# Selective scan with routed experts on one core: ids and weights of a scatter written ahead of the state product

## The diff under test

GpSimd's order of work in the slots 0, 4, 8 and 12 of the batches from 2 on is changed. Before, the state product of the slot came first, then the ids and weights of the choice, then a wait for them, then two scatters. Now the ids and weights (with the wait for the scatters of the choice before, or for the rows, slots and reciprocals of the batch) come first, then the state product, then the wait for ids and weights and the two scatters. The advance of `idb` to the next batch moves along with the last choice. The last two batches' rows, scattered behind the stage, are left as they were.

```diff
+            def write_meta(b, p, k):
+
+                words = rows[:].bitcast(U32)[:, p]
+                if k == 0:
+                    pool.wait_ge(S["rows_ready"], b + 1)
+                    pool.wait_ge(S["slots_ready"], b + 1)
+                    pool.wait_ge(S["rc_ready"], b + 1)
+                    pool.sem_inc(S["passed"], 1)
+                    nc.gpsimd.tensor_copy(words[:, :, ID], idb[:]).then_inc(S["meta"], 1)
+                else:
+                    pool.wait_ge(S["sc_done"], b * 256 + 64 * k)
+                    pool.sem_inc(S["passed"], 1)
+                    nc.gpsimd.tensor_scalar(words[:, :, ID], words[:, :, ID], 1, None,
+                                            ALU.add).then_inc(S["meta"], 1)
+                nc.gpsimd.tensor_tensor(words[:, :, WEIGHT].bitcast(F32), ex[:, p, :, k],
+                                        rc[:, p], ALU.mult).then_inc(S["meta"], 1)
+                if k == TOPK - 1:
+                    pool.wait_ge(S["meta"], b * META + 2)
+                    pool.sem_inc(S["passed"], 1)
+                    nc.gpsimd.tensor_scalar(idb[:], idb[:], TOPK * L, None, ALU.add
+                                            ).then_inc(S["meta"], 1)
+
             def scatter(b, p, k, j):
-                words = rows[:].bitcast(U32)[:, p]
                 if j == 0:
-                    if k == 0:
-                        pool.wait_ge(S["rows_ready"], b + 1)
...
-                    pool.wait_ge(S["meta"], b * META + 2 * k + 2)
+                    pool.wait_ge(S["meta"], b * META + 2 * k + 2 + (k == TOPK - 1))
                     pool.sem_inc(S["passed"], 1)
-                    if k == TOPK - 1:
-                        nc.gpsimd.tensor_scalar(idb[:], idb[:], TOPK * L, None, ALU.add
-                                                ).then_inc(S["meta"], 1)
                 c = j * TOPK + k
                 nc.gpsimd.indirect_dma_start(
                     rows_d, bass.IndirectOffsetOnAxis(ap=slu[:, p, c:c + 1], axis=0),
-                    words[:, j, :], None).then_inc(S["sc_done"], 16)
-                if j == 0 and k == TOPK - 1:
-                    pool.wait_ge(S["meta"], (b + 1) * META)
-                    pool.sem_inc(S["passed"], 1)
+                    rows[:].bitcast(U32)[:, p, j, :], None).then_inc(S["sc_done"], 16)
...
             def batch(b, p):
                 for n in range(NS):
+                    if n % JT == 0 and not early(b, 2):
+                        write_meta(b - 2, p, n // JT)
                     scaled_state(b, n)
```

More of the change, by code:

```diff
@@ L794, in scatter @@
             def scatter(b, p, k, j):
-                words = rows[:].bitcast(U32)[:, p]
                 if j == 0:
-                    if k == 0:
-                        pool.wait_ge(S["rows_ready"], b + 1)
-                        pool.wait_ge(S["slots_ready"], b + 1)
-                        pool.wait_ge(S["rc_ready"], b + 1)
-                        pool.sem_inc(S["passed"], 1)
[L802 to L810, removed]
-                    pool.wait_ge(S["meta"], b * META + 2 * k + 2)
+                    pool.wait_ge(S["meta"], b * META + 2 * k + 2 + (k == TOPK - 1))
```

## The program it belongs to

```python
def _selective_scan(u, delta, A, B, C, D):
    deltaA = jnp.exp(jnp.einsum('bld,dn->bldn', delta, A))
    deltaBu = jnp.einsum('bld,bln,bld->bldn', delta, B, u)
    def step(h, inp):
        dA, dBu, Ct = inp
        h = dA * h + dBu
        y = jnp.einsum('bdn,bn->bd', h, Ct)
        return (h, y)
    ...
    return y + u * D
...
delta = jax.nn.softplus(dr @ dt_proj_w + dt_proj_b)
y = _selective_scan(xs, delta, A, Bm, Cm, D_param)
...
logits = x @ router_weight.T + router_bias
top_v, top_i = jax.lax.top_k(logits, TOP_K)          # TOP_K = 4
probs = jax.nn.softmax(top_v, axis=-1)
routing = jnp.zeros((t, E)).at[jnp.arange(t)[:, None], top_i].set(probs)
...                                                  # out_e: every expert's output
out = jnp.einsum('eth,te->th', out_e, routing)
```

## Baseline

| | before |
|---|---|
| median of 3 runs | 1735.1 us |
| the profiled execution's own time | 1731.26 us |
| its span | 1729.5 us |
| VectorE (DVE) busy | 1459.0 us, 84% |
| TensorE (PE) busy | 1444.7 us, 84% |
| GpSimd (POOL) busy | 1246.0 us, 72% |
| ScalarE (ACT) busy | 1061.4 us, 61% |
| state products on GpSimd (L759) | 256, 604.4 us |
| scans on VectorE (L937) | 256, 585.0 us |
| scatters on GpSimd (L817) | 224, 226.2 us |

### Its profile

The page is one execution under the profiler, slowest core; times in us unless marked ns, Lnnn a source line. Parts: engine busy times, 40 slices in busy tenths (PEclk is TensorE's granted clock), DMA queues, the critical chain, the costliest instruction groups (busy, mean ns, idle before and its releaser), DMA issues. The chain is left out here.

```text
span 1729.5 us, 27434 instructions
## 1 busy us (share of the span) xinstructions
PE 1444.7 (84%) x7081; PEld 834.9 (48%) x7081; DVE 1459.0 (84%) x2106; ACT 1061.4 (61%) x2135; POOL 1246.0 (72%) x1060
## 2 busy tenths in 40 slices
PE   3588888888888898898888988772499999999966
PEld 1233334333333343343333433331499999999822
DVE  3699999999999999999999999995377777777747
ACT  2765775766767757667677576544366666766601
POOL 3166688888888888898888888887476767667700
PEclk9699999999999999999999999996699999999989
DMA  6122222232322222322323223224244444444378
GB/s 74 56 74 72 80 97 91 83 117 79 109 90 101 96 93 84 116 78 109 95 99 104 83 85 109 72 81 133 83 117 119 115 114 122 117 117 118 102 269 289
DMA packets 139305, 183.52 MB, mean 106 GB/s; under 512 B 47683, under 2 KB 113999, under 8 KB 130966
## 3 DMA queue, kind: packets, MB, share of 16 engines
q1 hardware_dynamic: 108054, 133.75, 25.0%
q0 software_dynamic: 21504, 42.26, 7.1%
q10 hardware_dynamic: 9600, 5.79, 1.1%
HBM read 127.21 MB, written 56.60 MB: 106 GB/s over the span
## 5 line engine op out<-in xcount | busy, mean ns | idle before, releaser
L759 POOL TENSOR_TENSOR hc<-hs_wd,cs_bd 128x1024 f32<-128x1024 f32 x256 | 604.4, 2363 | 85.8 <-DVE hs_wd L937 53.7
L937 DVE TENSOR_TENSOR_SCAN hs_wd<-dA,pD 128x1024 f32<-128x1024 f32 x256 | 585.0, 2285 | 7.8
L1254 PE MATMUL pY<-hc,ident 128*128 128x512 f32 x1024 | 514.8, 622 | 1.8 <-POOL hc L759 0.9
L1498 POOL DMA_INDIRECT expert_out<-yo,xr x288 | 286.5, 995 | 129.5 <-issue 99.7
L926 DVE TENSOR_TENSOR pD<-du,pB 128x1024 f32<-128x1024 f32 x256 | 313.9, 1226 | 31.0 <-PE pB L1245 7.1
L1254 PEld LDWEIGHTS pY<-hc,ident 128*128 128x128 f32 x1024 | 199.9, 199 | 194.8 <-issue 184.2
L817 POOL DMA_INDIRECT expert_rows<-rows,slu x224 | 226.2, 1010 | 83.1 <-issue 37.0
L569 ACT ACTIVATE dA<-delta,a_neg 128x512 f32<-128x512 f32 x256 | 182.6, 713 | 140.0 <-DVE hs_wd L937 73.6
L1559 DVE TENSOR_SCALAR ut<-pU,bu 128x256 f32<-128x256 f32 x288 | 126.3, 480 | 110.8 <-PE pU L1627 110.2
L572 ACT ACTIVATE dA<-delta,a_neg 128x511 f32<-128x511 f32 x256 | 181.0, 707 | 0.0
L1643 PE MATMUL pO<-hs_wd,it 128*128 x1152 | 175.4, 288 | 0.0
(11 more groups left out here) (215 smaller groups left out, 2030.4 us busy)
## 6 DMA issues: line engine op xcount, KB each, us to landing
cs_bd<-c_rows SPq DMA_DIRECT2D x64, 1024.0 KB, 4.6
xr<-expert_rows SPq DMA_DIRECT2D x144, 194.0 KB
yk<-expert_out SPq DMA_DIRECT2D x16, 1024.0 KB, 8.1
expert_out<-yo,xr POOLq DMA_INDIRECT x288
xa<-in_L_attn_x_dram SPq DMA_DIRECT2D x16, 256.0 KB, 2.9
xb<-in_L_attn_x_dram SPq DMA_DIRECT2D x16, 256.0 KB, 3.3
x_mid<-x1s SPq DMA_DIRECT2D x16, 256.0 KB, 2.5
xm<-x_mid SPq DMA_DIRECT2D x16, 256.0 KB, 5.3
```

The costliest lines, as they stand in the source:

```text
L759: nc.gpsimd.tensor_tensor(hc[:, n % RING].rearrange("p (h l) -> p h l", h=HALF), hs[:, n % RING].rearrange("p (h l) -> p h l", h=HALF), cs ...
L937: nc.vector.tensor_tensor_scan(hs[:, n % RING], dA[:, n % RING], pD[:], 0.0, ALU.mult, ALU.add).then_inc(S["h_done"], 1)
L1254: last = mm(pY[:, h * L:(h + 1) * L], ident[:], hc[:, n % RING, h * L:(h + 1) * L], start=(n == 0), stop=(n == NS - 1))
L1498: nc.gpsimd.indirect_dma_start(yk_d, bass.IndirectOffsetOnAxis(ap=ids[:, u, sx, ID:ID + 1], axis=0), yo[:, u % 4, sx, :], None, bounds_che ...
```

## Timing with the edit

About level: a run takes 0.47% less time than it did.

The changed kernel takes 1726.3 us (median of 4 runs, 1723.35 to 1730.71) beside 1735.8 us for the kernel before in the same comparison (1734.65 to 1736.65): 9.4 us less, a ratio of 0.9953 with a 95% interval of 0.9938 to 0.9968. Faster, inside the predicted range and short of the predicted 1721.5.

What follows compares the result with a forecast made beforehand. The prediction took VectorE as the scan stage's bound, busy 66.22 of 69.00 us in one batch. Its single gain, 13 x 1.06 = 13.8 us, led to a forecast of 1721.5 us, range 1717.5 to 1729.5.

Steps and rivals of the forecast that it cites:

- GpSimd's saved time is worth nothing by itself: Scan stage: GpSimd time merely saved gains nothing; only where its work delays VectorE counts; other choices' removed gaps gain nothing.
- delta waits for slot 13's product: VectorE's delta, 1.19 us fastest, 3.31 median, seems to stand still until GpSimd's slot 13 product ends, finishing 1.08 us behind.
- the write finds room ahead of slot 12's product: Ids and weights fit GpSimd's 0.81 us idle ahead of slot 12's product, which starts as before.
- The strongest way to slower: Earlier write waits for scatters: slot 12's product 1.0 us late cancels the gain; 0.5 more per batch, about 1742; slower 0.04.
- 13 x 1.06 = 13.8 us: Scan stage: in thirteen batches with scatters and a delta, delta ends 1.06 us earlier; 13.8 us, 0.8% of the whole.

## Afterwards

### Why the prediction was right, and a little too high in its gain

The main cause: VectorE bounds the scan stage, and its step size (delta) stood still in nearly every batch until GpSimd's state product of slot 13 was over. The change lets that product start about a microsecond earlier, so delta takes 2.27 us instead of 3.31 at the median, and the kernel takes 1726.3 us instead of 1735.8.

**That GpSimd's saved time is worth nothing by itself: right.** With ids and weights of three choices ahead and only the last choice's put back, the kernel took 1738.9 us beside 1735.0, no gain at all. With only the last choice's ahead it took 1728.5 beside 1735.0, most of the gain by the medians, with an interval (0.9948 to 0.9987) that holds all of it. GpSimd's scatters stood 31.5 us less in front of a wait, and 27.6 us of that turned into waits of the state products.

**That delta waits for slot 13's product: right.** In all 15 batches of the changed kernel's profile in which a product runs beside delta, delta ends 1.08 to 1.10 us behind that product, whenever it started. In the kernel before it does so in 14 of 15 (1.08 to 1.11 us); in the one left, delta began 0.80 us ahead of the product and took 1.22 us, and the product took 2.64 us instead of 2.36:

```profile
749.94 1.22 DVE L916 SCALAR_TENSOR_TENSOR delta<-zt,az 128x1024 f32<-128x1024 f32 x1
...
750.74 2.64 POOL L759 TENSOR_TENSOR hc<-hs_wd,cs_bd 128x1024 f32<-128x1024 f32 x1
```

With GpSimd's product of delta and input (du) taken ahead of slot 13's product in the kernel before, so that this product can only start behind delta, each delta took 1.2 us and the kernel 1717.8 us beside 1733.5. So the change takes less than half of what delta lost (11.5 us of 26.5), and that swap took all of it. The prediction took the standstill from one batch; what made it safe was that the 1.08 us left behind the product were nearly the shortest delta, 1.19 us.

The Trainium skill, "SBUF — State Buffer", section "Who interferes with whom", states it as a rule: "A DVE instruction with two SBUF inputs contends with a GpSimd instruction that reads SBUF, not with one that only writes it". The Trainium skill, "SBUF — State Buffer", section "SBUF: two separate sides", calls the ports that the two engines share an exclusive lock: the instruction that starts first has them for its whole length, and the other blocks. The traces agree: delta reads two SBUF tiles and is held to the end of a 2.36 us product, while the scan, which reads one SBUF tile and one in PSUM, takes 2273 to 2289 ns in each of its 256 executions in both kernels, whether a product runs beside it or not. They differ on who starts first: by its recorded start delta was up to 0.22 us ahead of the product and was held all the same. That the ports are the reason was not tested by itself: no run gave delta an input in PSUM.

**That the write finds room ahead of slot 12's product: right.** The strongest way to slower was that the earlier write would wait for the scatters of the choice before to land. It did not: in all 13 batches with scatters and a delta in the changed kernel's profile the write follows GpSimd's operation before it without a gap, and slot 12's product still waits 1.0 us or more for TensorE behind it.

**The size, 13 x 1.06 = 13.8 us: too large, 9.4 measured.** The term holds in batches in which nothing else holds VectorE up: from 265 us on, the five periods from one delta's start to the next that hold no wait for TensorE's spread B rows take 67.6 to 67.9 us in the changed kernel's profile, and the six such periods of the kernel before 68.5 to 68.8, 0.95 us more on the mean. Two things are missing from the sum.

First, in the profile of the kernel before one delta had started ahead of the product and took 1.22 us (the lines above); its fellow in the changed kernel takes 2.28. So 12 batches won about 1.05 us and one lost as much, and delta fell by 11.5 us in the profiles (46.0 to 34.4, rounded), not 13.8. Whether the executions without a profile have such a batch isn't known.

Second, VectorE loses more time waiting for the B rows: 15.2 us in the changed kernel's profile beside 7.1 before. The waits all lie at the drive (VectorE's product of du and a B row) for slot 13. Of the 8.1 us more, 2.6 are no effect of the change: they come at 192 us, ahead of the first scatter (215 us) and of anything that the change touches. The other 5.5 come behind it. This is the longest wait, in the changed kernel's timelines of TensorE and VectorE, and the granted clock around it (stretches with busy times of PE, PEld, DVE, ACT, POOL, then the clock):

```profile
732.27 3.51 PE L1257 MATMUL pY<-hc,ident 128*128 128x512 f32 x4
...
733.02 2.29 DVE L940 TENSOR_TENSOR_SCAN hs_wd<-dA,pD 128x1024 f32<-128x1024 f32 x1
738.26 1.23 DVE L929 TENSOR_TENSOR pD<-du,pB 128x1024 f32<-128x1024 f32 x1 [2.95 <-PE pB L1248]
```

```profile
722.00:728.00 6.00, 4.42 (x11) 1.51 (x9) 5.81 (x11) 5.92 (x18) 5.50 (x4) 1.00 0.47 186
728.00:734.00 6.00, 5.80 (x9) 2.13 (x10) 5.72 (x4) 4.66 (x12) 4.92 (x6) 0.56 0.08 23
734.00:740.00 6.00, 6.00 (x17) 2.32 (x16) 3.01 (x3) 2.52 (x4) 3.32 (x6) 0.87 0.18 38
```

TensorE had idled in part of the first 6 us (4.42 busy); then its granted clock fell to about the lower of its two levels, 1.2 GHz (0.56 on average), four matmuls of its sums took 3.51 us, which took 1.88 at 724.54 and at 738.50 under the full clock, and while it caught up VectorE stood 2.95 us. With six microseconds of TensorE's work left out in each batch of both kernels, these waits were nearly gone (2.8 us before, 0.2 after) and the change was worth 15.6 us by the medians, 13.4 by the ratios, its interval about 8 to 19. That points to TensorE for the missing part and doesn't show it: the interval holds 9.4 as well, and delta itself saved 14.4 us in that pair and not 11.5. Why the changed kernel's profile has more of these waits stays open too: from 60 to 1180 us the granted clock was short of the full one by the same amount in both (46.1 and 46.4 us, summed), so the sum of its falls doesn't tell the two apart.

So the two profiles differ by only 4.1 us in the scan stage (1090.0 and 1085.9 us), close to the 11.5 us that delta saved less the 8.1 of longer waits, where the medians differ by 9.4; how the 9.4 are made up in the other executions, no profile shows. Behind the last scan, where nothing was changed, the profiled execution took 564.3 us beside 561.8; the other five profiles lie between 561.3 and 566.7, so that difference shows no effect of the change.

### What to carry to other kernels

Before valuing time saved on an engine that isn't the bound, look on the engine that is for instructions of one shape whose durations differ: the excess can be a wait that no idle time shows. If it is, it ends at a fixed distance behind something on another engine, as delta did, 1.08 to 1.11 us behind the product. Here a VectorE operation with two inputs in SBUF paid for GpSimd's start time, and letting it run ahead of the product gained more (15.7 us) than bringing the product forward (9.4). When the bound shrinks by a few per cent, sum the waits for the next engine as well: of the 11.5 us that delta saved in the profiles the medians gained 9.4, and of the 26.5 us saved with delta ahead of the product 15.7, while the waits for the B rows grew by 8.1 and 9.1.

### What the runs showed of the hardware

- The loser's recorded start may lie ahead of the winner's. With the last choice's write put back, delta is recorded from 962.13 and the product from 962.28, and still delta ended 1.08 us behind the product. A lead of 0.15 us in the records didn't make delta first, nor did the largest such lead of all, 0.22 us (812.00 and 812.22, in the kernel before with part of TensorE's sums left out); a lead of 0.80 us did (749.94 and 750.74, in the kernel before).
- A scatter that waits for a small GpSimd write starts 0.82 us behind it in the kernel before (34.6 us of idle time in 42 waits); with the write one product earlier it starts 0.16 us behind the product.
